# A twelve-layer perceiver on one core: two sets of 32 key products moved out of their own stages

## The chip, the cores and the metric

The kernel runs on one core of a Trainium2 chip. The metric is the device time of one execution in microseconds (us). The engines are PE (TensorE), DVE (VectorE), ACT (ScalarE), POOL (GpSimd) and SP, which only starts transfers.

## The reference

The input x is 32 batches of 32 tokens with 128 channels. Twelve layers follow in four levels, each of the form x = x + f(layernorm(x)). In every level the first layer looks at a context ctx_1024 of 32 batches x 257 rows x 128. The change touches what four of the layers do with that context or around it:

```python
# L0 ffn: a product of rounded values
q_lhs = jnp.clip(jnp.round(lhs / lhs_scale), -127, 127); q_rhs = ...
acc = lax.dot_general(q_lhs, q_rhs, ...)          # acc * lhs_scale * rhs_scale
# L1 xattn: cross attention, 16 heads of 8, no biases
q = x @ Wq;  k, v = (context @ Wkv)[..., :128], (context @ Wkv)[..., 128:]
weights = softmax(einsum('bhid,bhjd->bhij', q * scale, k));  attn = weights @ v
# L1 ffn: a mixture of 16 experts, top 2, capacity 128 tokens, hidden 512
y = gelu(buf @ w1 + b1) @ w2 + b2
# L2 xattn: an LSTM over the 32 tokens, which looks at the context in each step
q = h @ Wq.T;  scores = einsum('bc,bsc->bs', q, context)
alpha = softmax(scores);  ctx = alpha @ context
attn = tanh(concat([ctx, h]) @ Wout.T + b_out)
```

The LSTM kernel takes `h @ (Wq.T @ context.T)` in the other order: Wq.T times the context is made once, as `scored_ctxT`, and each of the 32 steps then multiplies it with h.

## The kernel before, in words

The program is a row of stages, each a Block in which every engine has its own list of instructions in a fixed order; engines meet only at semaphores, and a Block ends when all engines are through. The order of the stages around the change is: `cross_attention` L0x, `self_attention` L0a, `int8_matmul`, `cross_attention` L1x, `laplacian_attention`, then `mixture` L1f (`self_attention`, `route`, `scattered_experts`), then `context_lstm`. The context stands transposed in SBUF (`ctxT`) all the time. Each stage ends with a `Norm`: DVE takes the statistics and normalises eight tiles, PE transposes them, ACT copies them to `zT`. Where PE would be idle it multiplies a constant by a constant (`stay_busy`, L249, 128x512 bf16); these products are used by nobody.

`cross_attention` loops over 32 batches k. PE's order in one turn of the loop is: `turn(k, c)` for the four groups of heads (transposes of the exponentials, L972), `scores(k+1)` (L963), `weigh(k)` (L981, L986), `keys_values(k+2)` (L946 the keys, L950 the values). ACT does four exponentials (L1028), copies the keys (L1022) and two of the transposed groups (L1035). DVE takes the maxima (L1061), normalises, copies the values (L1054) and the other two groups (L1066). After each fourth batch a tile of the output is made and added (L1097), and the next but one scores wait for that add. Twice the loop also holds DVE work of the next norm.

`scattered_experts` runs 16 experts. PE's order for expert e is the first product (L1877, waits for `loaded`), `dispatch(e+1)` (L1861), the second product (L1891). The weights of an expert, 514 KB, are read by SP into one of `ahead` buffers; four here in L1f. The load of expert e+ahead waits for `fc2_done` of expert e (L1846). The results are scattered to memory by POOL (L1981) and read back by SP (L1854) when all have been written; DVE adds them (L1963), and the norm follows.

`context_lstm` begins with a Block in which PE makes the 32 key products of 128x257 (L2073), ACT copies each with a factor of 0.5 (L2094), then PE makes the last context rows (L2077), which wait for DVE's `cleared` (three memsets of banks, L2060 to L2062), and eight products for the gates of x (L2086), which ACT copies (L2102). The loop over the 32 steps is the next Block.

Of the kernel before, what the change touches and what calls it, by code (L numbers as in the profile page):

```python
# [24 lines left out]
P = 128  # L25
D = 128
# [19 lines left out]
FIRST_SEM, LAST_SEM = 122, 250  # L46
# [289 lines left out]
class ContextRows:  # L336


    def __init__(self, env, stack, ctxT, rows_done, rows_ready):
        self.env, self.ctxT = env, ctxT  # L340
        self.rows_done, self.rows_ready = rows_done, rows_ready
        self.rows = env.sb(stack, "projected_ctx", [P, BATCH, 2, D])

# [12 lines left out]
    def rows_on_scalar(self, act, first, banks):  # L356
        nc, PS = self.env.nc, self.env.PS
        for i, bank in enumerate(banks):
            n = first + i
            act.wait_ge(self.rows_done, n + 1)  # L360
            nc.scalar.copy(self.rows[:, 2 * n:2 * n + 2, :, :].rearrange("p b c d -> p (b c d)"), PS[:, bank, :]
                           ).then_inc(self.rows_ready, 1)

# [115 lines left out]
def self_attention(env, layer, R, qsrc, kvsrc, scale, onto, causal=False, biases=True, rope=None, qk_rope=False,  # L479
                   loads=None):  # L480
# [14 lines left out]
    with ExitStack() as s:  # L495
# [45 lines left out]
        with nc.Block() as block:  # L541
            @block.tensor
            def _(pe):
# [145 lines left out]
                else:  # L689
                    stay_busy(env, 16, 7)  # L690

            @block.scalar
            def _(act):
# [55 lines left out]
                if norm.turned is not None:  # L749
                    norm.on_scalar(act)  # L750

# [113 lines left out]
def cross_attention(env, layer, X, ctxT, qT, dk, scale, biases, onto, early=None):  # L865
# [23 lines left out]
    with ExitStack() as s:  # L889
        kT = [env.sb(s, f"kT{y}", [P, KEYS]) for y in range(2)]  # L890
# [18 lines left out]
        with nc.Block() as block:  # L909
# [34 lines left out]
            def _(pe):  # L944
                def keys_values(k):
                    nc.tensor.matmul(PS[:, bank_of(k, KEY), 0:KEYS], w("k"), ctxT[:, k * KEYS:(k + 1) * KEYS],  # L946
                                     start=True, stop=True).then_inc(S["k_projected"], 1)
# [6 lines left out]
                def scores(k):  # L954
                    pe.wait_ge(S["kT_ready"], k + 1)
# [6 lines left out]
                    for c in range(n_c):  # L962
                        last = nc.tensor.matmul(PS[:, bank_of(k, c), 0:KEYS], qbd[k % 2][row(c), :, :], kT[k % 2][row(c), :],  # L963
# [55 lines left out]
            def _(act):  # L1019
# [19 lines left out]
                keys(0)  # L1039
                keys(1)  # L1040
                for k in range(BATCH):
                    exp(k)
                    if 1 <= k < LAST:
# [280 lines left out]
def int8_matmul(env, X, z, onto):  # L1324
# [7 lines left out]
    with ExitStack() as s:  # L1332
# [13 lines left out]
        with nc.Block() as block:  # L1346
# [43 lines left out]
            def _(pe):  # L1390
                stay_busy(env, 8, 5)
# [3 lines left out]
                stay_busy(env, 12, 5)  # L1395
# [14 lines left out]
            def _(act):  # L1410
                act.wait_ge(S["copied"], 1)
# [387 lines left out]
def scattered_experts(env, X, Y, onto, z, scale, shift, gates, gatesT, places, kept, capacity, scratch, dram, b2,  # L1799
                     n_experts, hidden, func, ahead=2):  # L1800
# [14 lines left out]
    XIN, SLOTS_OUT, HIDDEN, B2, SPARE = 0, (1, 4), (2, 3), (5, 6), 7  # L1815
    chosen, numbers = kept
    slots = [P, TILES, C]
    full = [P, 2 * TILES, n_experts]
    with ExitStack() as s:
        wt = [env.sb(s, f"expert{i}", [P, cols]) for i in range(ahead)]  # L1820
        slot_of = [env.sb(s, f"slot_of{i}", slots) for i in range(2)]
# [3 lines left out]
        back = (slot_of[0] if capacity > P else env.sb(s, "back", [P, TILES, 2 * D]))[:, :, :].rearrange(  # L1825
            "p t c -> p (t c)").rearrange("p (n t d) -> p n t d", n=2, d=D)
# [8 lines left out]
        loaded = [env.sem(s, f"expert_loaded{i}") for i in range(ahead)]  # L1835
        fetched = [env.sem(s, f"fetched{i}") for i in range(4)]
        norm = onto(s)
        with nc.Block() as block:
            @block.sync
            def _(sp):  # L1840
                for e in range(ahead):
                    sp.dma_start(wt[e][:, :], dram[e, :, :]).then_inc(loaded[e], 16)
                for e in range(n_experts):
                    if e + ahead < n_experts:
                        sp.wait_ge(S["fc2_done"], e + 1)
                        sp.dma_start(wt[e % ahead][:, :], dram[e + ahead, :, :]).then_inc(loaded[e % ahead], 16)  # L1846
# [10 lines left out]
            def _(pe):  # L1857
# [14 lines left out]
                for e in range(n_experts):  # L1872
                    x, w = e % 2, e % ahead
                    pe.wait_ge(loaded[w], (e // ahead + 1) * LOADED)
# [26 lines left out]
            def _(act):  # L1901
                for e in range(n_experts):
# [3 lines left out]
                    for f in range(n_f):  # L1906
                        if f % 2 == 0:
# [3 lines left out]
                                             bias=wt[e % ahead][:, at:at + 1])  # L1911
                    act.drain()
                    act.sem_inc(S["hidden_ready"], 1)
                norm.on_scalar(act)
# [72 lines left out]
def context_lstm(env, X, zT, ctxT, products, onto):  # L1987
# [15 lines left out]
    KEYS_IN = (1, 2, 6, 7)  # L2003
    HALF = 4
    with ExitStack() as s:
        keysT = env.sb(s, "scored_ctxT", [P, BATCH, KEYS])
        rows = products.rows
# [25 lines left out]
        names = ("weights_ready", "gx_done", "gx_ready", "keys_done", "keys_ready", "last_rows_done", "cleared",  # L2033
# [7 lines left out]
        with nc.Block() as block:  # L2041
# [27 lines left out]
            def _(pe):  # L2069
                for b in range(BATCH):  # L2070
                    if b >= 4:
                        pe.wait_ge(S["keys_ready"], b - 3)
                    nc.tensor.matmul(PS[:, KEYS_IN[b % 4], 0:KEYS], w("q"), ctxT[:, b, :], start=True, stop=True  # L2073
                                     ).then_inc(S["keys_done"], 1)
# [5 lines left out]
                pe.wait_ge(S["keys_ready"], BATCH)  # L2080
# [10 lines left out]
            def _(act):  # L2091
                for b in range(BATCH):
                    act.wait_ge(S["keys_done"], b + 1)
                    nc.scalar.activation(keysT[:, b, :], PS[:, KEYS_IN[b % 4], 0:KEYS], ACT.Copy, scale=0.5  # L2094
                                         ).then_inc(S["keys_ready"], 1)
# [214 lines left out]
def perceiver(nc, dram, wcols, ccols, x_in, out):  # L2310
    with ExitStack() as top:
# [21 lines left out]
        rows_made = top.enter_context(nc.semaphore("rows_made"))  # L2333
        env.own_rows = env.sb(top, "own_rows", [P, 16], mybir.dt.uint32)
# [86 lines left out]
        def level0():  # L2421
# [9 lines left out]
            with ExitStack() as s:  # L2431
                qT = env.sb(s, "qT", [P, TOKENS])
                z = env.sb(s, "z", [P, TILES, D])
                self_attention(env, "L0a_", X, zT, zT, 8 ** -0.5, lambda t, spare, banks, busy: Norm(env, t, X, z=z),
                               causal=True, loads=place_bias)
# [116 lines left out]
```

## Time and profile before

| | us |
|---|---|
| median of 3 runs | 1307.09 (1306.38 to 1310.84) |
| the profiled execution, its own time | 1311.77 |
| its span, first to last instruction | 1310.0 |
| PE busy | 1139.3 (87%) |
| DVE busy | 683.2 (52%) |
| ACT busy | 460.8 (35%) |
| POOL busy | 169.3 (13%) |
| mean granted clock of PE | 0.95 |

The granted clock is a share of 2.4 GHz; PE has two levels, 1.0 (2.4 GHz) and 0.5 (1.2 GHz), and a number between them is a mean over a stretch. In the span, `int8_matmul` lies at 201 to 223 us, L1x at 223 to 376, the experts of L1f at 455 to 541, the first Block of the LSTM at 541 to 567 and its loop at 567 to 940.

### The profile page before, as it was taken

To read this page: it belongs to the slowest core of one execution; us is meant where nothing else is said; L and a number is where in the kernel's file an instruction comes from. 1 tells how busy PE (TensorE), PEld (TensorE's weight loads), DVE (VectorE), ACT (ScalarE), POOL (GpSimd) and SP (SyncE) were. 2 spreads that over 40 slices of the span, in tenths; PEclk is the share of its full clock that TensorE was granted. 3 is DMA by queue.
4 is the path that set the end of the run, shared out by engine and by line. 5 is a ranking of instruction groups with operands and counts; after the bars stand their busy time and mean duration, and the time that the engine had idled before them with its cause. 6 is when DMAs were issued, how large, how long until landed. Compare 5 with 4: busy or idle time off the path is not lost. (4 is left out here: it accounts for less than half of the span.)

```text
span 1310.0 us, 40862 instructions
## 1 busy us (share of the span) xinstructions
PE 1139.3 (87%) x17731; PEld 805.1 (61%) x17731; DVE 683.2 (52%) x2090; ACT 460.8 (35%) x1259; POOL 169.3 (13%) x242
## 2 busy tenths in 40 slices
PE   5988886999978899889889999999887789878699
PEld 3777553787755799555555555555554569545466
DVE  3676666888867643423333333333465563346533
ACT  2444351766746344341111111111244312124233
POOL 3212101111110065000000000000001044300000
PEclk9999889999998899899999999999998889978989
DMA  9000000000000044100000000000003113200011
GB/s 375 2 2 1 1 3 1 2 2 2 2 1 3 24 139 129 34 3 3 3 3 4 4 3 3 3 4 3 3 3 92 42 38 89 69 1 2 2 40 40
DMA packets 13841, 38.60 MB, mean 29 GB/s; under 512 B 3345, under 2 KB 7441, under 8 KB 13154
## 3 DMA queue, kind: packets, MB, share of 16 engines
q1 hardware_dynamic: 11618, 33.92, 8.3%
q8 instruction: 138, 2.26, 0.7%
q0 software_dynamic: 2048, 2.12, 0.5%
q14 instruction: 37, 0.30, 0.1%
HBM read 31.27 MB, written 4.76 MB: 28 GB/s over the span
## 5 line engine op out<-in xcount | busy, mean ns | idle before, releaser
L2129 PE MATMUL banks<-scored_ctxT,h_spread 128*8 128x257 f32 x2048 | 123.6, 381 | 14.1 <-DVE h_spread L2252 14.1
L435 POOL TENSOR_TENSOR rstd<-var_eps,constants 128x4 f32<-128x4 f32 (+3 forms) x29 | 30.4, 1048 | 738.6 <-DVE var_eps L404 738.6
L2141 PE MATMUL banks<-projected_ctx,probsT_spread 128*8 128x128 f32 x4096 | 124.3, 273 | 0.0
L1028 ACT ACTIVATE probs<-banks,minus_top 128x257 f32<-128x257 f32 x192 | 88.8, 473 | 78.6 <-DVE minus_top L1061 78.6
L2141 PEld LDWEIGHTS banks<-projected_ctx,probsT_spread 128*8 128x8 f32 x4096 | 102.1, 90 | 19.8 <-DVE probsT_spread L2223 10.7
L2129 PEld LDWEIGHTS banks<-scored_ctxT,h_spread 128*8 128x8 f32 x2048 | 50.1, 90 | 87.2 <-DVE h_spread L2252 40.6
L249 PE MATMUL banks<-constants,same_place 128*128 128x512 bf16 x356 | 92.9, 414 | 11.9 <-DMA slot_of<-by_token_L2f_ 3.5
L2206 ACT ACTIVATE probs<-banks,minus_top 128x257 f32<-128x257 f32 x64 | 30.5, 477 | 146.8 <-DVE minus_top L2228 146.8
L972 PE MATMUL banks<-constants,probs 128*86 128x128 f32 x576 | 77.0, 275 | 4.3 <-ACT probs L1028 4.3
L1061 DVE TENSOR_REDUCE minus_top<-banks 128x2 f32<-128x514 f32 x96 | 63.3, 687 | 30.6 <-PE banks L963 30.6
L249 PEld LDWEIGHTS banks<-constants,same_place 128*128 128x128 bf16 x356 | 35.7, 105 | 57.8 <-issue 15.2
L972 PEld LDWEIGHTS banks<-constants,probs 128*86 128x86 f32 x576 | 63.6, 122 | 6.5 <-ACT probs L1028 6.4
L2223 DVE TENSOR_TENSOR probsT_spread<-banks,constants 128x128 f32<-128x128 f32 x128 | 31.3, 286 | 64.2 <-PE banks L2135 64.2
L981 PE MATMUL banks<-probsT,v 86*32 86x128 f32 (+1 forms) x1152 | 56.3, 279 | 9.1 <-DVE probsT L1066 6.6
L981 PEld LDWEIGHTS banks<-probsT,v 86*32 86x32 f32 (+1 forms) x1152 | 40.5, 119 | 31.9 <-DVE probsT L1066 19.8
L963 PE MATMUL banks<-kT,q_spread 32*128 32x257 f32 (+1 forms) x384 | 46.1, 429 | 14.7 <-DVE X L1097 7.9
L2228 DVE TENSOR_REDUCE minus_top<-banks 128x1 f32<-128x257 f32 x64 | 27.2, 426 | 59.0 <-PE banks L2129 56.0
L1035 ACT COPY probsT<-banks 86x384 f32<-86x384 f32 x96 | 42.6, 475 | 36.1 <-PE banks L972 36.1
L950 PE MATMUL banks<-weights,ctxT 128*86 128x128 f32 x384 | 53.0, 274 | 0.0
L950 PEld LDWEIGHTS banks<-weights,ctxT 128*86 128x86 f32 x384 | 48.4, 156 | 5.8 <-issue 0.2
L926 POOL TENSOR_TENSOR inv_own<-inv,constants 128x128 f32<-128x128 f32 x64 | 25.5, 399 | 198.7 <-DVE inv L1074 198.7
L2209 ACT ACTIVATE attn<-banks,weights 128x32 f32<-128x32 f32 x32 | 9.2, 287 | 119.3 <-PE banks L2115 119.3
(350 smaller groups left out, 2241.0 us busy)
## 6 DMA issues: line engine op xcount, KB each, us to landing
expert<-L1f_experts_dram SPq DMA_DIRECT2D x16, 514.0 KB, 4.2
ctxT<-ctxT_dram SPq DMA_DIRECT2D x1, 4112.0 KB, 15.2
expert<-L2f_experts_dram SPq DMA_DIRECT2D x8, 514.0 KB, 3.6
ctx_rows<-ctx_rows_dram SPq DMA_DIRECT2D x8, 480.0 KB
weights<-weights_dram SPq DMA_DIRECT2D x1, 3809.0 KB, 23.8
expert<-L3f_experts_dram SPq DMA_DIRECT2D x8, 257.0 KB, 2.6
by_token_L1f_<-zeros SPq DMA_DIRECT2D x1, 1024.0 KB, 22.1
by_token_L2f_<-zeros SPq DMA_DIRECT2D x1, 1024.0 KB, 24.0
```

What stands on the lines that cost most here:

```text
L249: env.nc.tensor.matmul(env.bank(bank), env.same_place[:, :], env.C[:, 0:BANK // 2].bitcast(BF16), start=True, stop=True)
L950: last = nc.tensor.matmul(PS[0:KCH, bank_of(k, VALUE), i * P:(i + 1) * P], ctxT[:, at:at + KCH], w("v"), start=True, stop=True)
L963: last = nc.tensor.matmul(PS[:, bank_of(k, c), 0:KEYS], qbd[k % 2][row(c), :, :], kT[k % 2][row(c), :], start=True, stop=True)
L972: last = nc.tensor.transpose(PS[0:KCH, bank_of(k, c), i * P:(i + 1) * P], probs[k % 2][:, c, i * KCH:(i + 1) * KCH], ident)
L981: last = nc.tensor.matmul(PS[row(c), bank_of(k, SUMS), 0:P], v[k % 2][:, i, row(c)], probsT[k % 2][:, c, i, :], start=i == 0, stop=i == 2)
L1028: nc.scalar.activation(probs[k % 2][:, c, 0:KEYS], PS[:, bank_of(k, c), 0:KEYS], ACT.Exp, bias=ntop[k % 2][:, c:c + 1], accum_out=total[k ...
L1035: nc.scalar.copy(probsT[k % 2][:, c, :, :], PS[0:KCH, bank_of(k, c), 0:3 * P].rearrange("p (i r) -> p i r", r=P)).then_inc(S["act_probsT"], 1)
L1061: nc.vector.tensor_reduce(ntop[k % 2][:, c:c + 2], PS[:, bank_of(k, c):bank_of(k, c) + 2, 0:KEYS], AX.X, ALU.max, negate=True).then_inc(S[ ...
L2129: last = nc.tensor.matmul(PS[32 * j:32 * j + 8, SCORES[x], 0:KEYS], hbd[:, j, HALF * x + i, :], keysT[:, 8 * j + HALF * x + i, :], start=i ...
L2141: last = nc.tensor.matmul(PS[32 * j:32 * j + 8, CTX, 0:D], pT[x][:, c, j, i, :], rows[:, 8 * j + HALF * x + i, c, :], start=x + i + c == 0 ...
L2206: nc.scalar.activation(probs[x][:, :], PS[:, SCORES[x], 0:KEYS], ACT.Exp, bias=ntop[x][:, :], accum_out=total[x][:, :]).then_inc(S["exped" ...
L2223: return nc.vector.tensor_tensor(pT[x][:, c, :, :, :], cols[:, :, HALF * x:HALF * (x + 1)] .unsqueeze(3).broadcast_to([P, 4, HALF, 8]), ov ...
```

## The change

The 32 key products of L1x (weight `L1x_k`) are made before their stage, by a new class `ContextKeys`: 9 in the tail of the self attention L0a, 12 in `int8_matmul`, 11 in its norm, each time in place of `stay_busy`. `cross_attention` L1x neither makes nor copies keys. The 32 products of the LSTM (`scored_ctxT`) are made after the last expert of L1f, in place of the `stay_busy` there, and copied by ACT in front of the norm's copies. `scattered_experts` of L1f now keeps two buffers of weights, as L2f did, where it kept four; what is read back goes into the two `slot_of` buffers taken as one, where it had a buffer of its own; its norm writes into `z`. The first semaphore number moves from 122 to 126, as four semaphores are now made outside the stages.

```diff
+    def keys_on_tensor(self, pe, banks):
+        for b in range(BATCH):
+            if b >= len(banks):
+                pe.wait_ge(self.keys_ready, b - len(banks) + 1)
+            nc.tensor.matmul(self.env.PS[:, banks[b % len(banks)], 0:KEYS], self.env.w("L2x_q"), self.ctxT[:, b, :],
+                             start=True, stop=True).then_inc(self.keys_done, 1)
+class ContextKeys:
+    def on_tensor(self, pe, first, n, banks):
+        for i in range(n):
+            if i >= len(banks):
+                pe.wait_ge(self.ready, first + i - len(banks) + 1)
+            nc.tensor.matmul(self.env.PS[:, banks[i % len(banks)], 0:KEYS], self.env.w(self.weight),
+                             self.ctxT[:, first + i, :], start=True, stop=True).then_inc(self.done, 1)
+    def on_scalar(self, act, first, n, banks):
+        for i in range(n):
+            act.wait_ge(self.done, first + i + 1)
+            nc.scalar.copy(self.all[:, first + i, :], ...).then_inc(self.ready, 1)
 ...
 self_attention, last thing on PE and on ACT:
-                    stay_busy(env, 16, 7)
+                    tail.on_tensor(pe, 0, 9, (7, 6, 5, 4))
+                    tail.on_scalar(act, 0, 9, (7, 6, 5, 4))
 ...
 int8_matmul, PE:
-                stay_busy(env, 8, 5)
+                keys.on_tensor(pe, 9, 6, (5, 6, 7))
                 pe.wait_ge(S["w_rounded"], 1)
 ...
-                stay_busy(env, 12, 5)
+                pe.wait_ge(keys.ready, 15)
+                keys.on_tensor(pe, 15, 6, (5, 6, 7))
                 pe.wait_ge(S["z_rounded"], 1)
 ...
 its norm, in place of 18 stay_busy:
+                def last_keys(pe):
+                    pe.wait_ge(keys.ready, 21)
+                    keys.on_tensor(pe, 21, 11, (5, 4, 6, 7))
+                    pe.wait_ge(keys.ready, BATCH)
 ...
 cross_attention:
+                    if made is None:
                         nc.tensor.matmul(PS[:, bank_of(k, KEY), 0:KEYS], w("k"), ctxT[:, k * KEYS:(k + 1) * KEYS], ...)
 ...
 scattered_experts:
-        wt = [env.sb(s, f"expert{i}", [P, cols]) for i in range(ahead)]
+        wt = [env.sb(s, f"expert{i}", [P, cols]) for i in range(2)]
 ...
-                stay_busy(env, 18, SPARE)
-                for i in range(3):
-                    pe.wait_ge(fetched[i], LOADED)
-                    stay_busy(env, 5, SPARE)
+                if products is not None:
+                    products.keys_on_tensor(pe, KEYS_IN)
 ...
 context_lstm, first Block:
-                for b in range(BATCH):
-                    if b >= 4:
-                        pe.wait_ge(S["keys_ready"], b - 3)
-                    nc.tensor.matmul(PS[:, KEYS_IN[b % 4], 0:KEYS], w("q"), ctxT[:, b, :], start=True, stop=True
-                                     ).then_inc(S["keys_done"], 1)
                 pe.wait_ge(S["cleared"], 1)
```

## Rows read from the trace of the kernel before

**Rows 1.** The page: its first line.

```profile
span 1310.0 us, 40862 instructions
```

**Rows 2.** Windows: stretch, length, busy time and instructions of each engine, PE's clock, DMA share, GB/s.

```profile
223.30:362.00 138.70, 127.81 (x1798) 105.42 (x1802) 112.88 (x297) 92.48 (x331) 25.57 (x65) 1.00 0.01 2
...
528.00:537.00 9.00, 7.12 (x25) 2.64 (x23) 7.95 (x36) 0.00 (x0) 1.26 (x2) 0.81 0.18 58
...
541.00:545.50 4.50, 4.34 (x10) 3.52 (x11) 3.14 (x16) 1.54 (x4) 0.00 (x0) 0.50 0.00 0
```

**Rows 3.** Timeline of L1x, one plain batch: start, length, engine, line, idle time before.

```profile
288.47 1.29 DVE L1061 TENSOR_REDUCE minus_top<-banks 128x2 f32<-128x514 f32 x2 [0.42 <-PE banks L963]
...
289.20 0.48 ACT L1028 ACTIVATE probs<-banks,minus_top 128x257 f32<-128x257 f32 x1 [0.88 <-DVE minus_top L1061]
...
290.52 1.47 PE L972 MATMUL banks<-constants,probs 128*86 128x128 f32 x12
...
292.70 1.29 DVE L1061 TENSOR_REDUCE minus_top<-banks 128x2 f32<-128x514 f32 x2 [0.42 <-PE banks L963]
```

**Rows 4.** Timeline of L1x, the first batch.

```profile
227.84 1.28 DVE L1061 TENSOR_REDUCE minus_top<-banks 128x2 f32<-128x514 f32 x2
...
231.78 1.29 DVE L1061 TENSOR_REDUCE minus_top<-banks 128x2 f32<-128x514 f32 x2 [0.94 <-PE banks L963]
```

**Rows 5.** Timeline of L1x, a batch in which a tile is added.

```profile
279.43 1.29 DVE L1061 TENSOR_REDUCE minus_top<-banks 128x2 f32<-128x514 f32 x2 [0.42 <-PE banks L963]
...
284.37 1.29 DVE L1061 TENSOR_REDUCE minus_top<-banks 128x2 f32<-128x514 f32 x2 [0.83 <-PE banks L963]
```

**Rows 6.** Timeline from the tail of L0a to the norm of the rounded product.

```profile
195.96 3.62 PE L249 MATMUL banks<-constants,same_place 128*128 128x512 bf16 x16
...
198.42 2.35 DVE L412 TENSOR_SCALAR z<-X,mean_var,rstd 128x128 f32<-128x128 f32 x8
...
204.34 0.49 PE L1393 MATMUL banks<-w_scale_diag,constants 128*128 128x128 f32 x2 [1.36 <-DVE w_rounded L1354]
...
209.42 4.05 PE L249 MATMUL banks<-constants,same_place 128*128 128x512 bf16 x18
...
217.08 2.49 PE L451 MATMUL banks<-constants,normed 128*128 128x128 f32 x8 [3.61 <-DVE normed L412]
```

**Rows 7.** Experts of L1f: SP's and PE's timeline, then landing times of the loads in four windows.

```profile
468.96 25.34 SPq L1846 DMA_DIRECT2D expert<-L1f_experts_dram  x8
...
472.34 1.06 PE L1877 MATMUL banks<-slots_inT,expert 128*128 128x128 f32 x8
...
expert<-L1f_experts_dram SPq DMA_DIRECT2D x5, 514.0 KB, 4.3
...
expert<-L1f_experts_dram SPq DMA_DIRECT2D x6, 514.0 KB, 3.4
...
expert<-L1f_experts_dram SPq DMA_DIRECT2D x1, 514.0 KB, 4.4
...
DMA to landing us min/median/max: 3.2/4.2/7.4
```

**Rows 8.** Timeline from the last expert to the norm.

```profile
521.65 4.05 PE L249 MATMUL banks<-constants,same_place 128*128 128x512 bf16 x18
...
537.03 1.10 PE L451 MATMUL banks<-constants,normed 128*128 128x128 f32 x4 [1.91 <-DVE normed L412]
```

**Rows 9.** Timeline of the first Block of the LSTM.

```profile
544.11 0.48 DVE L2062 MEMSET banks<- 128x512 f32 x1
...
545.82 12.20 ACT L2094 ACTIVATE scored_ctxT<-banks 128x257 f32<-128x257 f32 x28 [0.47 <-PE banks L2073]
...
557.52 0.41 PE L2077 MATMUL banks<-weights,ctxT 128*8 128x128 f32 x8
...
558.07 7.20 PE L2086 MATMUL banks<-zT,weights 128*128 128x512 f32 x16
...
559.30 7.47 ACT L2102 ACTIVATE gates_of_x<-banks,gate_bias 128x512 f32<-128x512 f32 x8 [1.28 <-PE banks L2086]
```

More of the change, by code:

```diff
@@ L889, in cross_attention @@
     with ExitStack() as s:
-        kT = [env.sb(s, f"kT{y}", [P, KEYS]) for y in range(2)]
+        if made is None:
+            kT = [env.sb(s, f"kT{y}", [P, KEYS]) for y in range(2)]
+        else:
+            kT = None
         v = [env.sb(s, f"v{y}", [KCH, 3, D]) for y in range(2)]
@@ L954, in scores @@
                 def scores(k):
-                    pe.wait_ge(S["kT_ready"], k + 1)
+                    if made is None:
+                        pe.wait_ge(S["kT_ready"], k + 1)
+                    kept = kT[k % 2] if made is None else made.all[:, k, :]
                     pe.wait_ge(S["q_ready"], k + 1)
@@ L1834, in scattered_experts @@
         S = {n: env.sem(s, n) for n in names}
[L1835 removed]
+        loaded = [env.sem(s, f"expert_loaded{i}") for i in range(2)]
         fetched = [env.sem(s, f"fetched{i}") for i in range(4)]
@@ L2002, in context_lstm @@
     TURNED, SCORES = (1, 2), (3, 4)
-    KEYS_IN = (1, 2, 6, 7)
     HALF = 4
     with ExitStack() as s:
-        keysT = env.sb(s, "scored_ctxT", [P, BATCH, KEYS])
-        rows = products.rows
+        keysT, rows = products.keys, products.rows
         lastrow = env.sb(s, "projected_ctx_last", [P, D])
@@ L2449, in level1 @@
                 lambda act: products.rows_on_scalar(act, 0, (5, 2, 3)))))
-            mixture("L1f_", Y, 16, 512, 2 * TOKENS // 16, ACT.Gelu, 8 ** -0.5, True, lambda t: Norm(env, t, X, zT, busy=7),
+            mixture("L1f_", Y, 16, 512, 2 * TOKENS // 16, ACT.Gelu, 8 ** -0.5, True, lambda t: Norm(env, t, X, zT, z),
                     z=z, products=products)
@@ L2455, in mixture @@
             eps = float(np.finfo(np.float32).eps)
+            scale2, shift2, rest = env.w(layer + "ln2w"), env.w(layer + "ln2b"), (env.w(layer + "b2"), n, hidden, func)
+            rows_first = None
+            if products is not None:
+                rows_first = (lambda pe: products.rows_on_tensor(pe, 3, (7, 6, 5)),
+                              lambda act: products.rows_on_scalar(act, 3, (7, 6, 5)))
+            self_attention(env, layer, Y, zT, zT, scale,
+                           lambda t, spare, banks, busy: Norm(env, t, Y, zT, z, scale2, shift2,
+                                                              banks=banks, busy=busy, meanwhile=rows_first),
+                           causal=causal, loads=loads)
+            if products is not None:
+                products.room_for_keys(keys_done, keys_ready)
             with ExitStack() as s:
@@ L2472, in mixture @@
                                  (lists[layer], by_token[layer], listed[layer], scattered[layer]),
-                                 dram[layer + "experts"], *rest, ahead=4 if layer == "L1f_" else 2)
+                                 dram[layer + "experts"], *rest, products=products)
         def levels12():
```

101 lines of the change are left out of this document (62 added, 39 removed).

## The prediction

> **What bounds the kernel now.** I read the page first, for the span of 1310.0 us [rows 1], then the windows of the stages that the diff names, then their timelines. The windows say what to ask of each stage. In L1x PE is busy 127.81 of 138.70 us, DVE 112.88, ACT 92.48 [rows 2]: PE bounds it, if the busy time is really on the path. The timeline of a plain batch shows that it is. A turn of the loop takes 292.70 - 288.47 = 4.23 us [rows 3]. The first exponential starts at 289.20 and ends at 289.68, but the transposes that use it start only at 290.52, 0.84 us later: PE is in between still at the keys and values of batch k+2. In the experts of L1f PE runs without a gap, and the loads are early, having four buffers. At the head of the LSTM one chain is open to the eye: the key products run until 557.5 and nothing else of the stage can start before them; the gates follow at 558.07, and ACT ends at 559.30 + 7.47 = 566.77 [rows 9].
>
> **Price of a key product.** 28 copies follow each other in 12.20 us, 0.436 us each, with ACT waiting for PE [rows 9]; so that is PE's price at full clock. 32 of them are 13.9 us. The stretch 541 to 545.5 had a clock of 0.50 [rows 2], where one takes twice that.
>
> **LSTM head, removed: 32 products and their copies.** What comes next is not the gates at once: PE then waits for DVE's `cleared`, which was long over before. The last memset ends at 544.11 + 0.48 = 544.59 [rows 9]; 0.1 for the drain and the semaphore; the last context rows take 558.07 - 557.52 = 0.55; so the gates start at 545.25 in place of 558.07. From their start to ACT's end it was 566.77 - 558.07 = 8.70, which would give 553.95, a gain of 12.8. But PE will have been idle from about 539.5 to 544.7 before it, and after a shorter pause the clock was 0.50 for the first four us [rows 2]. A gate product at half clock takes 2 x 0.85 = 1.7 us, where ACT needs 7.47 / 8 = 0.93 for its copy. Two to three of them at half clock put ACT's end 1.6 us later. **Gain 11.2**, bounds 12.8 (full clock) and 10 (half clock for 7 us).
>
> **LSTM keys, added behind the last expert.** PE started the fillers there at 521.65 and the norm's transposes at 537.03 [rows 8]: 15.4 us of cover for 13.9 + 0.5 us. ACT has nothing to do meanwhile. Cost 0; without that cover each further product costs 0.44. At a clock of 0.5 they would take 28 us and stick out by 13. The clock was 0.81 in the stretch 528 to 537 [rows 2], but that came after PE's wait of 2.2 us for the read-back, which the new order doesn't have.
>
> **Key products of L1x, added in three places.** Nine behind L0a: PE from 195.96, 9 x 0.436 = 3.9, the last copy 0.4 plus 0.3 of latency, over at 200.6; DVE ends at 198.42 + 2.35 = 200.77 [rows 6]. Cost 0, with 0.2 to spare. Six at the head of the rounded product: from 201.1 to 203.9, and PE is wanted at 204.34 [rows 6]. Cost 0. Six in place of 12 fillers: 16 fillers took 3.62, 0.226 each [rows 6], so 12 are 2.7, and six keys 2.6. Cost 0, at most 0.5 if a bank comes free late, as DVE waits for what follows. Eleven in the norm: 209.42 + 4.8 = 214.2, and the transposes start at 217.08 [rows 6]. Cost 0; if the shorter idle keeps the clock up, up to 1.2 better.
>
> **L1x, without keys.** A plain turn loses 0.44 of PE, 4.23 to 3.8. DVE was idle 0.42 in it [rows 3], so DVE's bound is 3.81. The third bound is the chain maximum, four exponentials, last transpose, scores, maximum. It was measured alone: in the first batch PE has no keys or values before the transposes, and the turn takes 231.78 - 227.84 = 3.94 [rows 4]. I take 3.94: the next thing late is ACT's last exponential. 14 plain turns x 0.29 = 4.1. The turn after a tile was added takes 288.47 - 284.37 = 4.10 [rows 3, 5]: 5 x 0.16 = 0.8. A turn with an added tile takes 284.37 - 279.43 = 4.94 [rows 5]; it is DVE's chain up to the add, and only values that arrive earlier help: 7 x 0.1 = 0.7. Four turns are DVE's own, with the norm's statistics: 0. The first maximum has two key products in front of it: 0.9. **Gain 6.5**, bounds 4 (only the plain turns) and 32 x 0.3 = 9.6.
>
> **Two buffers for experts.** The load of expert e+2 now starts when the second product of e is done. The load issued there at 468.96 would be wanted by the product at 472.34 [rows 7]: 3.38 us. The loads took 4.3 in the median of the first five, 3.4 of the next six and 4.4 at the last [rows 7]. Each expert whose load takes longer makes PE wait by the difference, and the next load of the same buffer starts that much later; the expert between hides behind it, so seven steps count of fourteen: three at 4.3 (0.9 each, 2.8), two at 3.4 (0), two in the time of the scatters at 4.4 (1.0 each, 2.0), and 0.03 for each semaphore. **Loss 5.0.** The list read by SP in the middle moves with it by 2.8, and POOL's scatters too, less than PE, so PE ends last. Bounds: all at the smallest, 3.2 [rows 7], 0; early ones of 4.9 and late ones of 4.9 throughout, 7 x 1.5 = 10.6 (4.9 is my estimate for loads beside POOL's small writes, from the 4.3 and 4.4, up by half a us).
>
> The Trainium skill's page "DMA: Bandwidth & Descriptors", section "Anatomy of one DMA — SWDGE (gpsimd) path", gives a fixed cost of about 2.0 us plus bytes / 436e3; for 526 KB that is 3.2 us, an estimate from that page. It is the floor of the loads here, not their median; by it there would be no stall at all, and the sum would be 5.0 us lower.
>
> Merging the read-back buffer, the norm's `z` and the semaphore numbers cost nothing: no instruction is added, and the semaphores are cleared as often as before.
>
> **Sum.** -11.2 - 6.5 + 5.0 = -12.7 us. The profiled execution would go from a span of 1310.0 to 1297.3. That execution took 1311.77 and the median of the runs shown is 1307.09; the difference carries over to the median: 1294.4.
>
> **Rivals.**
> *No stall.* The loads land in 3.4 or less, one at a time in flight: for it the six of 3.4, against it the five of 4.3 [rows 7], which fall beside POOL's list writes that stay. 1307.1 - 17.7 = 1289.4. This is also what the page's rule would give. Chance 0.15.
> *Stalls of 1.5.* Every counted load takes 4.9: 1307.1 - 17.7 + 10.6 = 1300. Chance 0.13.
> *L1x gives nothing.* The shorter turn meets a wait that I don't see, for instance the copies of transposed groups: 1307.1 - 11.2 + 5.0 = 1300.9. Against it: the 3.94 of the first batch. Chance 0.06.
> *The keys stick out behind the experts.* The clock falls there: 13 - 1 = 12 us lost, 1306.4. Against it: PE is never idle in that stretch. Chance 0.04.
> *Slower.* The loads are the bound of the mixture: with only two buffers, and POOL's small packets between, they take as long as the slowest load before, 7.4 [rows 7]; 7 x (7.4 - 3.38) = 28.1, so 1317.5. It decides from the point 17.7 + 3.9 = 7 x (L - 3.38), L = 6.5 us. Against it: the 7.4 belongs to four loads at once. Chance 0.02.
> *My forecast*: 0.60.
>
> **Numbers.** 1294.4 is the likeliest case; its own range is 1291.5 to 1297.5, from the bounds of the LSTM head and one us each way in the others. The range takes in "no stall" and the stalls of 1.5: 1288 to 1301.5. 0.3% (3.9 us) is about what a measurement of this kernel can tell from no change. Every case except the last two lies below 1303.2: faster 0.94, same 0.04, slower 0.02.
>
> **What would show it.** In the profile after: no L946 product in L1x, and maxima 3.9 us apart in plain batches; if they are 4.2 apart, PE was not the bound. The first Block of the LSTM some 14.5 us long (26 before), with PE waiting for `cleared` and the first gate products at half clock. Before every second L1877 of L1f a wait of PE for a DMA of `expert`, 0.5 to 1.5 us, fewer in the middle; the experts' stretch longer by 5 us. The norm's transposes behind it not later, counted from DVE's first add. The prediction fails if the landings change by more than half a us with two loads in flight, or if the clock falls in one of the stretches that now hold real products.

## The result, and the profile after

The changed kernel takes 1302.65 us (median of 19 runs, 1295.23 to 1310.67). The kernel before took 1310.84 in the same comparison (19 runs, 1304.35 to 1315.92). The ratio is 0.9944, with a 95% interval of 0.9928 to 0.9961: 7.3 us less, 5.1 to 9.4. (The two medians by themselves differ by 8.2; the text goes by the ratio.) The forecast was 12.7 less, from 1307.09 to 1294.4, with a range that ended at 1301.5. Two things lie between 1294.4 and 1302.65: the median of three runs that I started from was low (1310.84 is 3.75 more), and part of the 12.7 us did not come, 4.5 by the medians and 5.4 by the ratio. Counted from 1310.84, the forecast's range would have ended at 1305.25 and taken the result in, but only by its width: one step of it failed all the same, as is shown below.

The single runs of either kernel lie some ten microseconds apart, so one execution's span says little. The stages say more. In the table a stage begins and ends at an instruction that both kernels have: L1x from DVE's first operation to its first in the next stage, the experts from the first product of the first to the start of the last one's second product (8 instructions, 1.2 us), the tail from there to the norm's first transpose, the head from there to the first product of the LSTM's loop. "Plan" is what the prediction's terms say.

| us | before | after | difference | plan |
|---|---|---|---|---|
| L1x | 153.99 | 151.49 | -2.50 | -6.5 |
| experts | 55.54 | 60.28 | +4.74 | +5.0 |
| tail | 16.37 | 17.15 | +0.78 | 0 |
| head | 30.05 | 19.68 | -10.37 | -11.2 |
| sum | | | -7.35 | -12.7 |

The sum agrees with the measured 7.3, but each column is one execution: L1x alone varies by 3.4 us between executions of the same stage (below), so an agreement to 0.1 us is luck. The spans, 1310.0 [rows 1] and 1305.1, differ by less, because this execution had reached L1x 2.3 us later than that of before.

The page of the changed kernel, first line and busy times:

```profile
span 1305.1 us, 40621 instructions
...
PE 1126.5 (86%) x17609; PEld 795.5 (61%) x17634; DVE 682.3 (52%) x2090; ACT 465.6 (36%) x1259; POOL 168.2 (13%) x242
```

PE was busy for 1139.3 us before. It has 12.8 us less to do, and the kernel is 7.3 us shorter.

**The head of the LSTM.** The timeline of the changed kernel; columns are start, length, engine, line, operation, and in brackets the idle time before it and what ended it:

```profile
524.91 14.07 PE L354 MATMUL banks<-ctxT,weights 128*128 128x257 f32 x64
541.07 2.34 PE L494 MATMUL banks<-constants,z_latent 128*128 128x128 f32 x8 [2.09 <-DVE z_latent L455]
...
548.15 0.48 DVE L2122 MEMSET banks<- 128x512 f32 x1
548.72 0.62 PE L2132 MATMUL banks<-weights,ctxT 128*8 128x128 f32 x8 [5.30 <-DVEq L2123]
549.27 9.78 PE L2140 MATMUL banks<-zT,weights 128*128 128x512 f32 x16
...
554.79 5.65 ACT L2152 ACTIVATE gates_of_x<-banks,gate_bias 128x512 f32<-128x512 f32 x6 [0.57 <-PE banks L2140]
...
560.75 0.46 PE L2169 MATMUL banks<-gates_of_x,constants 128*128 128x128 f32 x2 [1.70 <-PEq L2101]
```

The keys (L354) now run behind the last expert for 14.07 us, 0.44 each, and end before DVE's norm needs PE. PE then waits for `cleared`, which DVE gives at the end of its whole list of preparations; the three memsets are its last part. In the first Block PE is idle for 5.30 us until it comes. The gates start 0.64 us after the last memset's end (549.27 against 548.15 + 0.48). Before, they started 558.07 - 537.03 = 21.04 us after the norm's first transpose [rows 8, 9]; now it is 549.27 - 541.07 = 8.20. That is the 12.8 of the prediction. From their start to ACT's end it is 554.79 + 5.65 - 549.27 = 11.17 us, where it was 8.70 [rows 9]: 2.5 are given back. The windows, here with L1x's, say why.

**L1x.** The timeline of its first two turns and of a plain one:

```profile
229.22 1.28 DVE L1113 TENSOR_REDUCE minus_top<-banks 128x2 f32<-128x514 f32 x2
...
230.55 2.79 PE L1023 MATMUL banks<-constants,probs 128*86 128x128 f32 x12 [1.84 <-ACT probs L1079]
...
234.28 1.29 DVE L1113 TENSOR_REDUCE minus_top<-banks 128x2 f32<-128x514 f32 x2 [1.55 <-PE banks L1014]
...
238.24 1.29 DVE L1113 TENSOR_REDUCE minus_top<-banks 128x2 f32<-128x514 f32 x2 [0.27 <-PE banks L1014]
...
242.20 1.29 DVE L1113 TENSOR_REDUCE minus_top<-banks 128x2 f32<-128x514 f32 x2 [0.27 <-PE banks L1014]
```

A plain turn takes 242.20 - 238.24 = 3.96 us, where it took 4.23 [rows 3]; the forecast was 3.94. But the first turn takes 234.28 - 229.22 = 5.06 where it took 3.94 [rows 4]. Its transposes take 2.79 us, where they took 1.90. PE had been idle for 1.84 us before them, but that is nothing new: it was idle just as long at this place in the kernel before.

```profile
229.17 1.90 PE L972 MATMUL banks<-constants,probs 128*86 128x128 f32 x12 [1.84 <-ACT probs L1028]
```

The difference lies ahead of this gap. From DVE's first operation of the stage to these transposes PE was busy for 3.33 of 5.91 us before, and is busy for 2.39 of 4.97 now, as two key products are gone. The windows of the changed kernel (length, then busy time and instructions of PE, PEld, DVE, ACT and POOL, then PE's granted clock):

```profile
231.00:233.00 2.00, 2.00 (x11) 1.76 (x9) 1.19 (x3) 1.13 (x5) 0.19 (x1) 0.50 0.00 0
...
360.00:362.00 2.00, 2.00 (x24) 1.86 (x17) 1.36 (x5) 1.88 (x8) 0.00 (x0) 0.52 0.03 8
...
370.00:372.00 2.00, 1.10 (x3) 0.66 (x5) 1.15 (x5) 0.00 (x0) 0.00 (x0) 0.58 0.05 8
...
549.00:551.00 2.00, 2.00 (x10) 0.84 (x3) 0.29 (x1) 0.00 (x0) 0.00 (x0) 0.50 0.00 0
...
553.00:555.00 2.00, 2.00 (x4) 0.75 (x3) 0.00 (x0) 1.34 (x2) 0.00 (x0) 0.59 0.00 0
```

The same windows of the kernel before:

```profile
231.00:233.00 2.00, 1.99 (x43) 1.55 (x43) 1.22 (x3) 1.07 (x5) 0.72 (x2) 1.00 0.00 0
...
360.00:362.00 2.00, 0.64 (x15) 0.23 (x15) 1.61 (x8) 0.40 (x2) 1.04 (x2) 1.00 0.01 4
...
370.00:372.00 2.00, 0.93 (x32) 0.84 (x32) 0.66 (x2) 0.15 (x1) 0.09 (x1) 1.00 0.00 0
```

Before, L1x ran at the full clock, 1.00 over the whole stage [rows 2]. Without the key products PE is at the lower of its two levels near the stage's beginning and near its end. The half clock at the gates lasts until 554.6 (a mean of 0.59 over 553 to 555), 5.4 us from their start.

**The experts.** PE's timeline around the first wait:

```profile
467.29 1.06 PE L1934 MATMUL banks<-slots_inT,expert 128*128 128x128 f32 x8
...
472.34 1.16 PE L1934 MATMUL banks<-slots_inT,expert 128*128 128x128 f32 x8 [1.31 <-DMA expert<-L1f_experts_dram]
```

The waits of the experts' stretch, in us in total, times, longest:

```profile
PEld banks L1934 <- DMA expert<-L1f_experts_dram: 4.1, 5, 1.5
PE banks L1934 <- DMA expert<-L1f_experts_dram: 3.1, 5, 1.3
```

The transfers of the same stretch, time from issue to landing:

```profile
DMA to landing us min/median/max: 3.2/3.8/4.8
```

Five experts wait for their load; the other waits end at about 480, 492, 507 and 515. An expert without a wait takes 3.57 us. The Trainium skill's formula that the prediction quotes (page "DMA: Bandwidth & Descriptors", section "Anatomy of one DMA — SWDGE (gpsimd) path") gives 3.2 us for a load, an estimate from that page. The page states the formula for transfers that GpSimd issues, and these are issued by SP. It agrees with the fastest landing, 3.2, and not with the median of 3.8, and the stretch without a stall that would follow from it did not come.

### The profile page after: what moved, and what is told of

Its sections match the earlier page's. It is cut to its first block and busy times, and to the rows that moved or that the text cites. A ratio compares the mean times of both kernels' runs of the same rounds, so it can differ in the third digit from the quotient of the medians.

```text
span 1305.1 us, 40621 instructions
## 1 busy us (share of the span) xinstructions
PE 1126.5 (86%) x17609; PEld 795.5 (61%) x17634; DVE 682.3 (52%) x2090; ACT 465.6 (36%) x1259; POOL 168.2 (13%) x242
## 5 line engine op out<-in xcount | busy, mean ns | idle before, releaser
L1023 PE MATMUL banks<-constants,probs 128*86 128x128 f32 x576 | 85.8, 285 | 4.6 <-ACT probs L1079 4.6
L249 PE MATMUL banks<-constants,same_place 128*128 128x512 bf16 x234 | 67.1, 438 | 12.2 <-DMA slot_of<-by_token_L2f_ 3.4
L999 PE MATMUL banks<-weights,ctxT 128*86 128x128 f32 x384 | 57.9, 289 | 0.9 <-PEq L1398 0.9
L249 PEld LDWEIGHTS banks<-constants,same_place 128*128 128x128 bf16 x259 | 27.1, 111 | 44.6 <-issue 16.1
L1118 DVE COPY probsT<-banks 86x384 f32<-86x384 f32 x96 | 49.7, 543 | 2.4 <-PE banks L1023 2.2
```

Source lines behind the costliest of these rows:

```text
L249: env.nc.tensor.matmul(env.bank(bank), env.same_place[:, :], env.C[:, 0:BANK // 2].bitcast(BF16), start=True, stop=True)
L999: last = nc.tensor.matmul(PS[0:KCH, bank_of(k, VALUE), i * P:(i + 1) * P], ctxT[:, at:at + KCH], w("v"), start=True, stop=True)
L1023: last = nc.tensor.transpose(PS[0:KCH, bank_of(k, c), i * P:(i + 1) * P], probs[k % 2][:, c, i * KCH:(i + 1) * KCH], ident)
L1118: nc.vector.tensor_copy(probsT[k % 2][:, c, :, :], PS[0:KCH, bank_of(k, c), 0:3 * P].rearrange("p (i r) -> p i r", r=P)).then_inc(S["dve_p ...
```

## The experiments

Where a ratio is given, it is to the kernel before, timed beside it on the same chip, with its 95% interval. Stage times are of one profiled execution each. The single repairs' intervals all overlap that of the changed kernel, so their effect is shown by the stages and not by the totals.

### The parts alone

**Only L1x.** The keys of L1x are made before their stage; the LSTM's keys stay in the LSTM, and L1f has its four buffers.

```diff
 mixture L1f:
-        wt = [... for i in range(2)]
+        wt = [... for i in range(4)]
-                    products.keys_on_tensor(pe, KEYS_IN)
+                    stay_busy(env, 18, SPARE)
 ...
 context_lstm, first Block:
+                products.keys_on_tensor(pe, (1, 2, 6, 7))
```

> The changed kernel with the LSTM part taken back: keys of the LSTM in their own Block, four expert buffers, a read-back buffer of its own; only the 32 key products of L1x stay moved. Theory A (half-clock stretches eat part of the gain): about 2.5 to 4 us faster than before, plain turns of L1x at 3.96 us, and at least one stretch of the L1x loop at clock 0.5 that the kernel before does not have. Theory B (the shortfall is not in L1x but in the experts and the LSTM): the full 6.5 us faster, L1x without a half-clock stretch.

Measured 1310.05 us against 1309.36, ratio 0.9982 (0.9953 to 1.0011), a gain of 2.4 that is within the noise of no change. Its L1x lasts 151.72 us, 2.3 less than before, and three turns of it are slow: the first two at 4.72 and 6.03 us, and the one with the norm's statistics at 5.67. The changed kernel has its slow ones at the first turn and the last. The granted clock was 0.50 from 231 to 237 us and from 309 to 312. So the loss in L1x is there without the rest of the change, and the turns that it falls on differ from one execution to another.

**Only the LSTM and the mixture.** L1x makes its keys itself, as before.

```diff
 self_attention, int8_matmul and its norm:
-                    tail.on_tensor(pe, 0, 9, (7, 6, 5, 4))
+                    stay_busy(env, 16, 7)
 ...
-                made=keys
```

> The changed kernel with the L1x part taken back: keys of L1x made in the loop as before, fillers where they were; the LSTM keys behind the experts and two expert buffers stay. Theory A: -10.4 (LSTM head) + 4.8 (loads) + 0 to 0.8 (read-back) = 5 us faster than before. Theory B (this part gives less than the profile after says): 0 to 2 us faster.

1303.43 us, ratio 0.9953 (0.9930 to 0.9977), a gain of 6.2. Its stages: L1x 153.98 as before, experts 59.59, tail 17.05, head 19.53. With the 2.4 of the other half it makes 8.6; the whole change gave 7.3 (5.1 to 9.4). The halves add up within their intervals, and most of the change's gain is this half.

**Two buffers alone.** The kernel before with one number changed.

```diff
-    ahead=4 if layer == "L1f_" else 2
+    ahead=2
```

> The kernel before with one number changed: two expert buffers in L1f in place of four. Theory A: 4.8 us slower, by five to ten waits of PE for the loads in the experts' stretch, every second expert. Rival (the stalls of the changed kernel come from something else, or are given back to POOL's scatters): within 1 us of before.

1313.78 us, ratio 1.0031 (1.0010 to 1.0052): 4.1 us slower. The experts last 60.18 us, 4.64 more. This price is there with no other part of the change.

### L1x: is it the clock?

**L1x filled.** Products of `stay_busy` where PE became idle: six before the first turn, two in each of the four turns with the norm's statistics, five before the last tile. The real work is the changed kernel's.

```diff
                 keys_values(1)
+                if made is not None:
+                    stay_busy(env, 6, 4)
                 for k in range(BATCH):
 ...
                     weigh(k)
+                    if made is not None and k in (16, 17, 28, 29):
+                        stay_busy(env, 2, bank_of(k, KEY))
 ...
+                if made is not None:
+                    stay_busy(env, 5, 0)
                 tile_out(TILES - 1)
```

> The changed kernel with unused products (128x512 bf16) where PE idles in L1x: 6 before the first transposes, 2 in each of the four turns that hold the norm's DVE work, 5 before the last tile. Theory A: no half-clock stretch in L1x, second maximum 3.95 us after the first (5.06 in the changed kernel), so 2 to 3.5 us faster than the changed kernel. Theory B (the slow turns have another cause): turn times as in the changed kernel, or longer by the fillers.

1300.57 us, ratio 0.9928 (0.9906 to 0.9951). PE's timeline of the first turn of this kernel, and the windows:

```profile
228.22 1.46 PE L249 MATMUL banks<-constants,same_place 128*128 128x512 bf16 x6
230.22 1.90 PE L1023 MATMUL banks<-constants,probs 128*86 128x128 f32 x12 [0.55 <-ACT probs L1085]
```

```profile
231.00:233.00 2.00, 1.99 (x25) 1.11 (x27) 1.06 (x4) 1.47 (x5) 0.52 (x2) 1.00 0.00 0
```

With useless work ahead of the transposes (3.69 of 4.97 us busy, and 0.55 us idle just before them) the clock stays at 1.00, the twelve transposes take 1.90 in place of 2.79, and the first turn 3.95 in place of 5.06. L1x lasts 148.30, 5.7 us less than before. The remaining 0.8 to the forecast of 6.5 are turns that cannot shorten (below). So the missing gain was clock, and this is shown in the stage.

**Fillers in the keys' place.** Two products of `stay_busy` in each turn, where the two halves of the key product had been.

```diff
                 def keys_values(k):
+                    if made is not None:
+                        stay_busy(env, 2, bank_of(k, KEY))
                     if made is None:
```

> The changed kernel with two unused products (128x512 bf16) in each turn of the L1x loop in the place of the key product: the same PE time as a key, no copy on ACT, no wait. Theory (a plain turn was bound by PE, and the gain in it is PE's time alone): plain turns back at 4.2 us, no half-clock stretch in L1x, the stage 1 us shorter than before at most. Rival (the gain came from ACT's copy of the keys or from the wait for it): plain turns at 3.96.

One run, 1297.77 us, too few for a verdict on the total. PE's first transposes and the windows of the whole stage:

```profile
228.69 1.90 PE L1025 MATMUL banks<-constants,probs 128*86 128x128 f32 x12 [1.85 <-ACT probs L1081]
```

```profile
222.95:374.82 151.87, 136.07 (x1947) 107.56 (x1947) 121.30 (x325) 90.51 (x324) 27.30 (x69) 1.00 0.01 2
```

The gap before the first transposes is as long as in the changed kernel, 1.85 us, and the clock is 1.00 over the whole stage. So the key products had not held the clock by filling that gap; PE's work around it was enough. Now PE's timeline of a plain turn, from one set of scores to the next:

```profile
286.30 0.72 PE L1016 MATMUL banks<-keysT,q_spread 32*128 32x257 f32 x8
...
287.94 0.61 PE L249 MATMUL banks<-constants,same_place 128*128 128x512 bf16 x2
288.38 0.82 PE L1001 MATMUL banks<-weights,ctxT 128*86 128x128 f32 x6
289.04 1.47 PE L1025 MATMUL banks<-constants,probs 128*86 128x128 f32 x12
290.44 0.72 PE L1016 MATMUL banks<-keysT,q_spread 32*128 32x257 f32 x8
```

PE has no gap again, and the turn takes 290.44 - 286.30 = 4.14 us, against 3.96 without the fillers and 4.23 with the keys. The missing 0.09 us to 4.23 is PE's time too: the fillers and the values take 289.04 - 287.94 = 1.10 us, and the keys and the values took 290.52 [rows 3] - 289.32 = 1.20.

```profile
289.32 0.70 PE L946 MATMUL banks<-ctxT,weights 128*128 128x257 f32 x2
```

The rival, that the gain came from ACT's copy of the keys or from the wait for it, falls, as these are gone here and the turn is long. A turn is as long as what PE has in it, down to 3.96, where PE waits within its transposes for ACT's exponentials (the twelve take 1.72 us in the changed kernel's plain turn and 1.47 here). No turn is at half clock: the first takes 3.95, the last 4.53. L1x lasts 151.87, as long as the changed kernel's five unfilled executions in their mean (151.94), so a filler in every turn costs about as much as it saves. I had expected at most 1 us less than before, and it was 2.1.

### The loads: does the lead fall short?

**Split loads.** Each expert's weights come in two transfers. The first half is read as soon as the first product has used its old content, the second as before; the bytes and the room are the same. PE's second product and ACT wait for the second half.

```diff
-                        sp.wait_ge(S["fc2_done"], e + 1)
-                        sp.dma_start(wt[e % 2][:, :], dram[e + 2, :, :])
+                        sp.wait_ge(S["fc1_done"], 2 * (e + 1))
+                        sp.dma_start(wt[e % 2][:, 0:hidden], dram[e + 2, :, 0:hidden])
+                        sp.wait_ge(S["fc2_done"], e + 1)
+                        sp.dma_start(wt[e % 2][:, hidden:], dram[e + 2, :, hidden:])
```

> The changed kernel with each expert's weights read in two halves with a semaphore each: the half of the first product (256 KB) is loaded as soon as the first product of expert e is done, the other half after the second product. Theory (two buffers cost 4.0 to 4.8 us because a whole buffer comes free only 3.4 us before it is wanted): no wait of PE for a load, the stretch from the first first product to the last second product at 55.5 us (60.3 in the changed kernel, 55.5 before), 4 to 5 us faster than the changed kernel. Rival (the loads are slow because of the writes beside them, however early they start): 58 us or more.

1300.77 us (7 runs), ratio 0.9931 (0.9902 to 0.9961). The experts last 56.23 us, 0.7 more than with four buffers. The waits of the stretch from 466 us on; none of PE's is for a load:

```profile
PEld banks L1953 <- ACTq L1978: 1.1, 2, 0.6
...
PE banks L1953 <- ACTq L1978: 0.4, 1, 0.4
```

The 0.7 us lie at the first expert alone: from its first product to the next expert's it is 4.27 us, 3.65 before, and ACT's table load starts 1.37 us after its copy of the slots where it started 0.48 after it before, behind a wait for PE's product. All others take 3.57. The loads still land in 3.3 us in the median and 4.5 at most. A load of half the size is hardly faster; the first half has some 2.7 us more lead, the 3.57 of an expert less 0.89 for its first product. So it was the lead, not the rate of the transfers: the theory of the prediction, and the rival in which the loads bound the mixture falls. A third buffer was not tried.

### The head: the wait for `cleared` and the half clock

**Gates first.** The last context rows, and the wait for `cleared` with them, move behind the eight gates.

```diff
-                pe.wait_ge(S["cleared"], 1)
-                for j in range(4):
-                    last = nc.tensor.matmul(PS[32 * j:32 * j + 8, CTX, 0:D], ...)
                 for i in range(4):
                     for half in range(2):
                         nc.tensor.matmul(PS[:, n % 3, :], w("ihx")..., ...)
+                pe.wait_ge(S["cleared"], 1)
+                for j in range(4):
+                    last = nc.tensor.matmul(PS[32 * j:32 * j + 8, CTX, 0:D], ...)
```

> The changed kernel with the eight gate products of the LSTM's first Block in front of the wait for cleared and the last context rows. Theory (the head is bound by DVE's memsets and then by half clock): gates start 3.6 to 4.1 us earlier, and some of them still at half clock; from the norm's transposes to the loop 15 to 16.5 us (19.7 in the changed kernel). Rival (ACT's copies or DVE's list bound the head): 19 us or more.

1299.75 us, ratio 0.9924 (0.9897 to 0.9952). PE's timeline of its head:

```profile
543.84 2.35 PE L494 MATMUL banks<-constants,z_latent 128*128 128x128 f32 x8 [1.31 <-DVE z_latent L455]
548.00 8.67 PE L2135 MATMUL banks<-zT,weights 128*128 128x512 f32 x16 [1.82 <-PEq L232]
```

The gates start 548.00 - 543.84 = 4.16 us after the transposes instead of 8.20. The head lasts 14.62 us, 5.1 less than in the changed kernel's execution. Of this 4.0 us are the wait. The rest is clock, and it varies: in the five executions whose head is the changed kernel's (the changed kernel, only the LSTM, L1x filled, keys as fillers, split loads) the gates start 8.2 us after the transposes each time, but take 8.56 to 9.78 us, and the head lasts 18.45 to 19.68, 19.05 in the mean. The wait that took the place of the 32 products was worth 4.0 us. I had expected a head of 15 to 16.5.

**LSTM filled.** Eight `stay_busy` products before the wait for `cleared`, in the changed kernel.

```diff
+                stay_busy(env, 8, 7)
                 pe.wait_ge(S["cleared"], 1)
```

> The changed kernel with 8 unused products (128x512 bf16) while PE waits for cleared. Their order is otherwise the same, so this tells the clock's share of the head: theory, 1.5 to 2.5 us less from the norm's transposes to the loop (17.2 to 18.2, from 19.7), with the gate products 0.9 us apart. Rival (the clock has no part): 19.7.

1302.62 us (10 runs), ratio 0.9950 (0.9927 to 0.9972). The head lasts 17.02 us, 2.7 less than in the changed kernel's execution and 2.0 less than the mean of the five. PE's timeline, and the windows:

```profile
538.57 3.57 PE L249 MATMUL banks<-constants,same_place 128*128 128x512 bf16 x8 [1.63 <-PEq L232]
...
542.54 7.13 PE L2141 MATMUL banks<-zT,weights 128*128 128x512 f32 x16
```

```profile
540.00:542.00 2.00, 2.00 (x6) 0.44 (x3) 1.78 (x8) 0.00 (x0) 0.00 (x0) 0.50 0.00 0
542.00:544.00 2.00, 2.00 (x13) 0.88 (x13) 0.30 (x2) 0.23 (x1) 0.00 (x0) 0.91 0.00 0
```

The fillers run at half clock in the wait, and the gates take 7.13 us instead of 9.78. So the 2.5 us between the forecast's 12.8 and the measured head are the clock at the gates. In the total nothing shows: a gain of 2 to 2.7 is at the edge of what the runs tell apart.

### The repairs together

**Three of them:** L1x filled, split loads, gates first.

> The changed kernel with the fillers in L1x, the split loads and the gates first. If the three causes are apart from each other: 3.2 + 4.4 + 3.7 = 11 us faster than the changed kernel, ratio to the kernel before 0.984 to 0.988. Rival (one gain eats another, by the clock): 6 us or less.

1295.76 us (6 runs), ratio 0.9885 (0.9848 to 0.9921); stages 148.26, 56.22, 17.26 and 14.63. Against the changed kernel's execution the three stages give 3.2 + 4.1 + 5.1 = 12.4 us, which is what the sum of separate causes asked for. The totals give less, (0.9944 - 0.9885) x 1310 = 7.7 us with some 5 either way, where I had expected 11; they leave open whether all of it arrives. The two intervals do not overlap, so that the three together gain is shown.

**The same kernel again:**

> The same kernel as all_three, timed beside four_edits: ratio to the kernel before 0.985 to 0.990.

1293.25 us (6 runs), ratio 0.9880 (0.9842 to 0.9918). The other stages repeat (56.24, 17.15, 14.56), but L1x lasted 149.76, since its last turn took 5.94 us: fillers in the gaps make a slow turn rarer and don't exclude it.

**Four edits:** these three, and fillers behind the LSTM keys and behind the norm's transposes.

```diff
                     products.keys_on_tensor(pe, KEYS_IN)
+                    stay_busy(env, 8, 3)
 ...
                 norm.on_tensor(pe)
+                if products is not None:
+                    stay_busy(env, 3, 3)
```

> The kernel with fillers in L1x, split loads and the gates first, and 8 more unused products behind the LSTM keys and 3 behind the norm's transposes, so that PE does not idle for 2 us before the gates. Theory: the gates start at full clock, from the norm's transposes to the loop 13 to 13.5 us (14.6 without them). Rival (the idle at the Block's border is enough for the half clock, or the clock falls at another place): 14.6.

1290.34 us (6 runs), ratio 0.9863 (0.9818 to 0.9908). PE's timeline:

```profile
531.54 1.89 PE L249 MATMUL banks<-constants,same_place 128*128 128x512 bf16 x8
...
536.08 0.81 PE L249 MATMUL banks<-constants,same_place 128*128 128x512 bf16 x3
538.01 7.33 PE L2150 MATMUL banks<-zT,weights 128*128 128x512 f32 x16 [1.12 <-PEq L232]
```

The gates now run at full clock (7.33 us for the sixteen, 8.67 with the gates first alone), and the head lasts 13.30, as expected. This is the fastest kernel of the study, 18.0 us (12.1 to 23.9) below the kernel before. Its interval overlaps that of the three repairs.

## Why the prediction was wrong, step by step

**L1x, the step that failed.** "Gain 6.5", bounds 4 and 9.6, with the clock's part put at nothing. It measured 2.5 in the changed kernel, and 2.05 in the mean of the five executions with moved keys and no fillers (151.94; single ones 149.87 to 153.31). The mechanism was right: plain turns 3.96 for a forecast of 3.94, turns after a tile 3.96 for 3.94, and the first maximum comes 0.9 earlier (3.64 us after DVE's first operation of the stage, 4.58 before: 229.22 - 225.58 and 227.84 [rows 4] - 223.26). One small term was not there: a turn with an added tile still takes 4.94, so the 0.7 from earlier values is nothing. What was missing from the sum is what the removed work had done besides: it had kept PE busy around gaps that were there all along (1.84 us before the first transposes in both kernels, 1.36 and 1.50 in the turn at 360 us), and with it gone the clock fell to 0.50 in the first turn (+1.12), in the last (5.49 against 4.63, +0.86), and behind it, where fillers at half clock held up the norm's transposes (+1.3: DVE's last add to the transposes took 371.19 to 374.48, and 372.69 to 374.65 before). I had priced the half clock for the LSTM, from a row, and had named a falling clock only for "stretches that now hold real products". I didn't ask it of the stage that loses products. My lower bound "only the plain turns" left no room for it. The filled kernel turns the account round: 5.7 of the 6.5.

**The LSTM's head.** "Gain 11.2"; 10.4 came in this execution, 11.0 by the mean of the five with this head (19.05 against 30.05). The wait for `cleared` took the place of the products to within 0.1 us of the working. The half clock cost 2.5 us here and not 1.6, since it lasted for 5.4 us of gates and not four; over the five executions it cost 1.25 to 2.5, 1.85 in the mean, so that my 1.6 was about right and this execution a costly one. All five gains, 10.4 to 11.6, lie inside the bounds. The "first four us" were read short: the row spans 4.5 us at 0.50.

**Two buffers.** "Loss 5.0"; 4.74 here, 4.64 alone, 3.6 to 6.4 over the seven executions with two buffers and whole loads. The form was a little other: I counted seven steps, five of about 0.9 or 1.0; there were five waits of 0.3 to 1.3 us, 3.1 in all, and the turn around one is longer by a little more than its idle time (467.29 to 472.34 is 5.05, that is 1.48 above 3.57, for an idle time of 1.31). The landings of this stretch were 3.2 to 4.8; before, the loads issued in it took 3.2 to 4.9.

**The covers.** "Cost 0" held in all of them. PE's timeline of the changed kernel from the tail of L0a to the norm:

```profile
198.58 4.08 PE L397 MATMUL banks<-ctxT,weights 128*128 128x257 f32 x18
203.72 2.85 PE L397 MATMUL banks<-ctxT,weights 128*128 128x257 f32 x12 [1.06 <-PEq L584]
206.96 0.49 PE L1445 MATMUL banks<-w_scale_diag,constants 128*128 128x128 f32 x2 [0.40 <-DVE w_rounded L1406]
...
212.06 5.00 PE L397 MATMUL banks<-ctxT,weights 128*128 128x257 f32 x22
219.81 2.40 PE L494 MATMUL banks<-constants,normed 128*128 128x128 f32 x8 [2.75 <-DVE normed L455]
```

The last copy of the nine behind L0a ends at 203.07, DVE at 203.39. PE is through with the first six of the head and idle for 0.40 us when DVE's `w_rounded` comes; the eleven in the norm end 2.75 us before the transposes. From DVE's rounded z to L1x it took 18.76 us, and 19.06 before. The keys behind the last expert ran at full clock and ended 2.09 us before they were in the way; the rival in which they stick out falls.

**The tail, open.** The forecast had 0; 0.78 more was measured. DVE's first add came 3.88 us after SP's read-back was issued, 3.09 before. But this varied: executions with moved LSTM keys or two buffers lie between 16.38 and 17.26, the kernel before at 16.37, and the one with only L1x changed, where this stage is as before, at 16.73. No experiment was made for it, so that it belongs to the change is not shown.

**The rivals.** "L1x gives nothing" came nearest: its gain would have been 6.2 us and 7.3 came. But its mechanism, a wait in the shorter turn, is not there, as plain turns take 3.96; its time is near by luck. "No stall" falls by the five waits, "stalls of 1.5" and "slower" by the landings. In all, 4.0 of the missing 5.4 us are L1x, 0.8 the head, 0.8 the tail, and the loads gave back 0.3.

## What to carry to other kernels

Before taking work off PE, look at where PE will then be idle: a price per removed product holds in the middle of a busy loop, but where PE has gaps anyway the removed work around them may be what holds the clock, and a few filler products there bring the rest of the gain (here 2.1 became 5.7 us). When a stage loses its long first step, list what the other engines still do there: 32 products gave way to a wait for DVE's preparations worth 4.0 us, and moving the eight gates ahead of it brought more than the 2.1 of the bare L1x change. A buffer given up costs, for each load that lands after its lead, the difference; splitting the load gave the lead back here without any room.

## What the runs showed of the hardware

The same idle time of PE did and did not lead to half clock. Before the first transposes of L1x it was 1.84 to 1.85 us in all nine executions without a filler in that gap. In the four with key products, or fillers in the keys' place, (3.15 to 3.33 us of PE's work between the stage's start and the transposes) the clock stayed at 1.00; in the five with neither (2.39 us) it fell to 0.50 in the first turns. I had expected a fall only of pauses like the 5.3 us in the LSTM. Which turns it struck differed between executions of the same L1x: first and last (5.06, 5.49), first two and one in the middle (4.72, 6.03, 5.67), and once the last in spite of fillers (5.94). So L1x without keys varies by 3.4 us with unchanged work, 149.87 to 153.31, where the three executions with keys agree within 0.02 us (153.98 to 154.00).

Most of the ten microseconds between single runs lie elsewhere. The loop of the LSTM takes 359.8 to 361.1 us in all executions; what comes after it, which neither the change nor the fillers aim at, takes 377.1 to 390.6. Why it varies was not looked into.

The 514 KB loads with one or two in flight beside POOL's small writes landed in 3.2 to 4.8 us; halved they still took 3.3 in the median.
